# Block-sparse attention: another order of the maxima units, the score units and the transposes on TensorE

### What does this kernel compute?

```python
# B=4, H=16 heads of 16, N=2048 tokens in 32 blocks of 64
att0 = einsum('bhqd,bhkd->bhqk', qb[:, :, 0], k) * scale          # block 0 sees all keys
out0 = einsum('bhqk,bhkd->bhqd', softmax(att0), v)
widx = stack([bi, bi - 1, minimum(bi + 1, nb - 1)], axis=1)       # the others see 3 blocks
att  = where(valid, einsum('bhnqd,bhnwkd->bhnqwk', qb[:, :, 1:], kb[:, :, widx]) * scale, -inf)
outw = einsum('bhnqwk,bhnwkd->bhnqd', softmax(att), vb[:, :, widx])
```

### Which lines change?

The maxima units are dealt in pairs, one pair ahead of every score unit; 8 units instead of 6 are done a group further ahead. Of five consecutive units one is now a 512-key unit (before: the last four of twenty). The transposes `turn_values` stand right ahead of the products `values_tail` and `values_first`. VectorE takes the maxima in the matching order.

```diff
-    EARLY = 6
+    EARLY = 8
+        def unit(v):
+            return (v // 5, None) if v % 5 == 4 else (None, v - v // 5)
...
-                if v < WINDOWS:
+                f, w = unit(v)
+                if f is None:
...
-                max_next(6, 8)
+                max_next(8, 10)
                 exp_unit(g, buf, 0)
+                max_next(10, 12)
                 exp_unit(g, buf, 1)
                 if has_prev:
                     turn_values(g - 1, 0)
-                max_next(8, 11)
-                if has_prev:
                     values_tail(g - 1, pbuf)
-                max_next(11, 13)
+                max_next(12, 14)
                 exp_unit(g, buf, 2)
+                max_next(14, 16)
                 exp_unit(g, buf, 3)
                 if has_prev:
                     turn_values(g - 1, 1)
-                max_next(13, 16)
                 values_first(g, buf, turn, 0)
                 max_next(16, 18)
                 exp_unit(g, buf, 4)
+                max_next(18, 20)
                 exp_unit(g, buf, 5)
-                max_next(18, 20)
                 values_first(g, buf, turn, 1)
                 values_edge(g, buf, 0)
...
                 exp_unit(g, buf, 6)
+                max_over_next(2, 4)
                 exp_unit(g, buf, 7)
-                max_over_next(2, 3)
                 values_window(g, buf, 1)
                 values_window(g, buf, 2)
-                max_over_next(3, 5)
+                max_over_next(4, 6)
                 exp_unit(g, buf, 8)
+                max_over_next(6, 8)
                 exp_unit(g, buf, 9)
-                max_over_next(5, 6)
...
-                take_next(6, 8)
+                take_next(8, 12)
                 if has_prev:
                     normalise(g - 1, 0)
-                take_next(8, 13)
+                take_next(12, 16)
                 if has_prev:
                     normalise(g - 1, 1)
-                take_next(13, 20)
+                take_next(16, 20)
...
-                take_over_next(2, 6)
+                take_over_next(2, 8)
```

More of the change, by code:

```diff
@@ L602, in max_unit @@
                 out, q, k = max_ps[v % 2], qs[buf], ks[buf]
-                if v < WINDOWS:
+                f, w = unit(v)
+                if f is None:
                     for i in range(2):
-                        qb = 2 * v + 1 + i
+                        qb = 2 * w + 1 + i
                         n = min(WIN, N - (qb - 1) * BLK)
@@ L610, in max_unit @@
                 else:
-                    first = BLK + (v - WINDOWS) * 512
+                    first = BLK + f * 512
                     last = pe.matmul(out[:], q[:, 0].rearrange("p j i -> p (j i)"), k[:, first:first + 512], start=True, stop=True)
@@ L809, in take_max @@
                     wait(dve, mT_done, g - BUFS + 1)
-                if v < WINDOWS - 1:
-                    dve.tensor_reduce(mx[buf][:, 2 * v + 1:2 * v + 3],
+                f, w = unit(v)
+                if f is None and w < WINDOWS - 1:
+                    dve.tensor_reduce(mx[buf][:, 2 * w + 1:2 * w + 3],
                                       max_ps[v % 2][:, 0:2 * WIN].rearrange("p (i k) -> p i k", i=2),
                                       AX.X, ALU.max).then_inc(max_taken, 1)
-                elif v == WINDOWS - 1:
+                elif f is None:
                     dve.tensor_reduce(mx[buf][:, NBLK - 1:NBLK], max_ps[v % 2][:, 0:2 * BLK],
@@ L817, in take_max @@
                 else:
-                    at = NBLK + v - WINDOWS
+                    at = NBLK + f
                     dve.tensor_reduce(mx[buf][:, at:at + 1], max_ps[v % 2][:], AX.X, ALU.max).then_inc(max_taken, 1)
```

### What did one profiled run look like?

How to read it: one execution, slowest core, us unless ns; L and a number is a source line. 1 busy time by engine, 2 the same in 40 slices (tenths; PEclk the granted TensorE clock), 3 DMA queues, 4 the chain that set the end, 5 groups by cost and what they waited for, 6 DMA issues and landing times. The chain is left out here.

```text
span 1454.6 us, 34913 instructions
## 1 busy us (share of the span) xinstructions
PE 1288.2 (89%) x11332; PEld 1075.9 (74%) x11332; DVE 1036.0 (71%) x2081; ACT 751.3 (52%) x1134; POOL 602.9 (41%) x704
## 2 busy tenths in 40 slices
PE   6988906999999999999999995699999999999997
PEld 5877805767777777777767764589999999989986
DVE  4864544666566665666656652599999999999996
ACT  3333300555555555555555554466666666666664
POOL 0220052122211222112221110599888888888885
PEclk9999955999999999999999998699999999999999
DMA  8999966667767777676776622322222222222210
GB/s 259 297 311 311 307 125 93 92 104 120 105 106 104 103 114 107 103 107 102 112 112 102 105 46 89 82 60 70 64 73 61 71 66 66 69 63 73 61 35 30
DMA packets 182650, 162.88 MB, mean 112 GB/s; under 512 B 86668, under 2 KB 154892, under 8 KB 176396
## 3 DMA queue, kind: packets, MB, share of 16 engines
q1 hardware_dynamic: 182600, 162.24, 54.5%
HBM read 90.18 MB, written 61.54 MB: 104 GB/s over the span
## 5 line engine op out<-in xcount | busy, mean ns | idle before, releaser
L779 ACT ACTIVATE at_prob<-at_exp_ps 128x1024 f32<-128x1024 f32 x320 | 310.3, 1021 | 269.6 <-PE at_exp_ps L623 269.5
L811 DVE TENSOR_REDUCE at_mx<-at_max_ps 128x2 f32<-128x384 f32 x480 | 249.3, 553 | 150.3 <-PE at_max_ps L608 147.5
L582 POOL CAST at_qs<-at_q_in 64x2048 fp32r<-64x2048 f32 x64 | 121.0, 1891 | 508.4 <-DMA at_q_in<-parts 438.5
L608 PE MATMUL at_max_ps<-at_ks,at_qs 128*128 128x192 f32 (+1 forms) x992 | 187.2, 301 | 98.6 <-DVE at_mx L811 55.2
L608 PEld LDWEIGHTS at_max_ps<-at_ks,at_qs 128*128 128x128 f32 x992 | 146.2, 197 | 155.7 <-DVE at_mx L811 87.1
L623 PE MATMUL at_exp_ps<-at_qs,at_ks 128*128 128x128 f32 (+2 forms) x1056 | 210.8, 338 | 1.1 <-DMA at_qs<-at_m_lo 1.1
L640 PE MATMUL at_o_ps<-at_prob,at_vals 128*17 128x64 f32 (+3 forms) x4608 | 199.0, 285 | 0.0
L623 PEld LDWEIGHTS at_exp_ps<-at_qs,at_ks 128*128 128x128 f32 x1056 | 152.2, 193 | 17.0 <-DMA at_qs<-at_m_lo 1.6
L640 PEld LDWEIGHTS at_o_ps<-at_prob,at_vals 128*17 128x17 f32 x4608 | 123.1, 97 | 42.0 <-ACT at_prob L779 7.6
L1091 PE MATMUL fi_gu_ps<-fi_wgu_hi,fi_ax_hi 128*128 128x512 f32 (+1 forms) x384 | 145.2, 378 | 1.8 <-DVE fi_h L1274 1.8
L1092 PE MATMUL fi_gu_ps<-fi_wgu_hi,fi_ax_lo 128*128 128x512 f32 (+1 forms) x384 | 145.0, 378 | 0.0
(11 more groups left out here) (150 smaller groups left out, 2772.7 us busy)
## 6 DMA issues: line engine op xcount, KB each, us to landing
at_q_in<-parts SPq DMA_DIRECT2D x192, 128.0 KB, 4.5
at_ks<-parts SPq DMA_DIRECT2D x192, 128.0 KB, 7.5
parts<-pr_part_hi SPq DMA_DIRECT2D x32, 512.0 KB, 4.4
parts<-pr_part_lo SPq DMA_DIRECT2D x32, 512.0 KB, 6.3
v_scr<-pr_v_out SPq DMA_DIRECT2D x32, 272.0 KB, 7.2
at_vals<-v_scr SPq DMA_DIRECT2D x64, 136.0 KB, 7.3
fi_x_kept<-fi_x SPq DMA_DIRECT2D x64, 136.0 KB, 2.0
pr_x_in<-in_L_attn_x_dram SPq DMA_DIRECT2D x16, 512.0 KB, 7.0
```

The costliest lines, as they stand in the source:

```text
L582: pool.tensor_copy(qs[buf][rows, :, j], q_in[buf][rows].rearrange("p (b i) -> p b i", i=BLK)).then_inc(q_spread, 1)
L608: last = pe.matmul(out[:, i * WIN:i * WIN + n], q[:, qb].rearrange("p j i -> p (j i)"), k[:, qb * BLK:qb * BLK + n], start=True, stop=True)
L779: act.activation(prob[:, u], exp_ps[u % 2][:], ACT.Exp, scale=SCALE).then_inc(exp_done, 1)
L811: dve.tensor_reduce(mx[buf][:, 2 * v + 1:2 * v + 3], max_ps[v % 2][:, 0:2 * WIN].rearrange("p (i k) -> p i k", i=2), AX.X, ALU.max).then_i ...
```

### How fast was the old version?

| what | value |
|---|---|
| time, median of 3 runs | 1458.58 us (1456.82 to 1460.92) |
| the profiled execution: its own time | 1456.58 us |
| its span | 1454.6 us |
| PE busy, whole span | 89% |
| PE busy from 400 to 700 us (in attention) | 273.61 of 300 us |
| DVE, ACT busy in the same stretch | 184.59, 161.39 us |
| granted TensorE clock there | 1.00 of full speed |
| DMA share there | 0.73 |
| transposes of maxima there (one per group) | 15, so 20.0 us per group |

### Did it help?

Faster: a run takes 0.92% less time than it did.

The changed kernel takes 1445.93 us (median of 4 runs, 1443.04 to 1447.18); the kernel before took 1459.07 us beside it. The ratio is 0.9908 with a 95% interval of 0.9887 to 0.9929: faster by 13 us, not by the 53 us that were forecast, and outside the range.

The account below looks back on a forecast made before the run. TensorE, waiting for VectorE to reduce score buffers, was taken as the bound: 2.5 us less wait per group gives 17.5 us, the key-load loop 17.8, friction 18.3; 1.7 us less for 31 groups is 53 us: 1406 us, between 1385 and 1440.

Parts of the forecast that it names:

- The bound: Attention stage: TensorE sets the pace at 20.0 us per group, stopped for long only by score buffers VectorE has not reduced.
- the transposes ahead of long products: Attention: with transposes placed there, normalisation no longer delays a reduction that TensorE is about to need.
- the sum of the new rhythm: Attention: two units, score unit, repeated, takes 2.2 us TensorE against 2.06 us VectorE; waits fall to 0.6 us per group.
- A score unit: Attention, TensorE: one score unit needs 1.11 / 2 = 0.55 us.
- VectorE's 2.06 us: Attention: VectorE's time for two pairs of maxima, with 1.03 us for each pair.
- The second limit: Attention: loop from splitting the maxima through key loads to the next split can't turn faster than about 17.8 us.
- the landing: Key loads in that loop: the last lands 7.6 us after its issue, near 521.0.
- TensorE's own need: Attention: TensorE alone would come to 17.5 us per group.

### Why the prediction failed

**Main cause.** The change gained 13 us (1459.07 to 1445.93 us) because it removed some 1.9 us of waits per group of two heads behind the two transposes `turn_values` and made about 1.5 us of new ones between its pairs of maxima: 20.16 us per group became 19.78. Both are waits of TensorE for VectorE to empty one of two score buffers. With VectorE's reductions reading half of the scores and TensorE's order left as changed, the kernel took 1413.93 us, 0.9741 of the time of the kernel before against 0.9908 with the change alone, 24 us less; pair, score unit, pair, which took 1.89 us from the first pair to the second score unit, took 1.49.

**The bound was read rightly.** The forecast said that TensorE sets the pace in attention and stops only for a buffer that is not yet reduced. The runs bear it out. With VectorE's normalisations alone moved behind the reductions that TensorE needs, the kernel before fell by 19 us to 1434.15 us, 0.67 us per group, more than the 0.38 us of the whole change. That the transposes ahead of long products would free these reductions was right too.

**The step that failed is the sum of the new rhythm.** The forecast set two pairs and two score units at 2.2 us of TensorE against 2.06 us of VectorE and concluded that nearly no wait for VectorE is left, 0.6 us per group. Measured are 2.16 us per group. Three things in it were wrong:

- A score unit was taken from the busy time of matmuls whose ends are modelled, 1.11 / 2 = 0.55 us. By the starts of what follows it takes 0.49 us (510.63 to 511.12 us in the run with halved reductions), and a pair 0.52 us. TensorE was thus thought slower than it is: two pairs and two score units need 2.0 us, not 2.2, and so no more than VectorE's 2.06. The Trainium skill, "TensorE: Matmul & The Clock Gate", section "Wait — 56ns, not 53.3ns?", gives 215.7 ns from start to start for 512 columns at full clock, an estimate of 0.43 us for a score unit's two matmuls; the 0.49 us measured here, with the weight loads between, lie between that and 0.55.
- VectorE's 2.06 us took every unit as one of two windows. The change puts one 512-key unit among every five, and its reduction takes 0.69 us: the four reductions of one block of two pairs and two score units took 1.02 + 0.69 + 0.55 = 2.26 us.
- Rates were compared where a delay decides. In each block VectorE starts empty: its first reduction begins 0.50 us after the pair's first matmul (508.55 to 509.05), two take 1.02 us, and the buffer's next user starts 0.06 us later. The second pair's second unit can't start before 0.50 + 1.02 + 0.06 = 1.58 us; TensorE would reach it after 1.25 us (510.11 to 511.36 with halved reductions). That is 0.33 us of wait in each block, and four of the five blocks of a group are of this kind, 1.3 us in all; the fifth holds score units of eight small matmuls and is longer. VectorE does not make up for it outside the blocks: it stood for 1.45 us ahead of this one, as it had no scores to reduce.

What the rhythm called for was more of TensorE's work between the pairs, as the old order of the score units gives it. With the second pair put back behind both score units, waits for VectorE fell to 0.63 us per group, the size that had been forecast for the change.

**The second limit was seen, and set too low.** The forecast let the loop of split, queue issues and landing of the keys turn in 17.8 us. With paired score units it bound at 19.40 us per group: 1429.76 us, with 1.5 us of wait for keys per group. The term that was short is the landing: a median of 7.6 us was taken for the last of six loads, though in a loop of 18.9 us the maxima began only 8.2 us after the last issue had ended (503.42 to 511.67 us), against 7.1 us in the sum; that is the whole difference of 1.1 us. In the changed kernel this loop didn't bind: with the queries issued earlier it took 1444.87 us, unchanged. But it lay close below: in the two runs in which most of the waits for VectorE had gone, it held a group at 19.40 us (paired score units) and 18.79 us (halved reductions, which also shorten the loop), against the change's 19.78. By their ratios, 0.9836 and 0.9741, it would have held the changed kernel between 1421 and 1435 us (an estimate), not at the 1406 us forecast. With half of each key load left out beside the paired score units, the kernel took 1378.47 us and 17.88 us per group; TensorE's own need, forecast as 17.5 us with 0.6 us of wait left in it, was nearly right.

**What stays open.** No run had whole key loads that arrive in time without another wait, so what the paired order would bring with all of its loads is inferred from the run that left half of them out, which also eases the DMA traffic of everything else. No run moved the 512-key units back alone, so their share of the new waits is not known.

### What carries over to other kernels?

When a producer and a consumer share two buffers, don't compare their rates over a cycle: follow the second buffer's hand-over with its start delay, from the moment the consumer is empty, and take durations from starts to starts, since modelled matmul ends make short stops look busy. Two units, then more producer work than the consumer needs for both, is better than an even deal with too little between. Before a schedule is tightened, measure the next limit (here the loop through the transfers) with the landing of its last transfer, not the median, and look for what a moved transfer will stand in front of.

### What did the runs show of the hardware?

In the run with paired score units and queries issued ahead of the maxima's transfers, TensorE stood for 1.33 us for those transfers and its granted clock then fell for some 7 us (an estimate from the clocks of the windows), so that 40 matmuls of a products block took 3.62 us in place of 1.93. The windows just before and in that stretch (busy times, then clock, DMA share, GB/s):

```profile
501.00:504.90 3.90, 2.64 (x26) 1.63 (x24) 2.87 (x6) 2.42 (x3) 1.85 (x1) 1.00 0.71 114
504.90:508.10 3.20, 3.13 (x20) 3.13 (x20) 0.06 (x1) 1.56 (x2) 1.93 (x2) 0.71 0.96 118
508.10:512.70 4.60, 4.60 (x46) 2.33 (x45) 1.65 (x4) 0.49 (x1) 0.00 (x0) 0.50 0.10 29
```

0.50 is the level of 1.2 GHz and 1.00 that of 2.4 GHz. With paired score units alone, TensorE stopped for keys in each group, for up to 2.2 us, and the clock reads 1.00 from 400 to 700 us; but after one such stop, of 1.73 us at 783 us, it reads 0.66 from 785 to 790 us, and after one of 1.66 us a group earlier 1.00. The Trainium skill, "TensorE: Matmul & The Clock Gate", section "What's actually happening", says that recent activity decides between these two levels; the 0.50 agrees, the 0.71 is a mean over both, and why one stop costs the clock and another of the same length doesn't no run here shows.
